# Reordering the opening of a step and ScalarE's exponents in a fused attention and feed-forward kernel

**Profiler page.** The page is one execution under the profiler, slowest core; times in us unless marked ns, Lnnn a source line. Parts: engine busy times, 40 slices in busy tenths (PEclk is TensorE's granted clock), DMA queues, the critical chain, the costliest instruction groups (busy, mean ns, idle before and its releaser), DMA issues.

```text
span 3367.9 us, 179889 instructions
## 1 busy us (share of the span) xinstructions
PE 3043.9 (90%) x71952; PEld 2471.9 (73%) x71952; DVE 2823.9 (84%) x5988; ACT 2762.6 (82%) x8799; POOL 2253.7 (67%) x2481
## 2 busy tenths in 40 slices
PE   6799999999999999999999999999999999999984
PEld 4477777777777777777777777777777777777773
DVE  4688888888888888888888888888888888888874
ACT  3488888888888888888888888888888888888882
POOL 2376676767667776666777666677766676676661
PEclk9899999999999999999999999999999999999996
DMA  2022111112111212111122111122211122211110
GB/s 88 10 60 50 51 50 49 53 53 68 47 51 51 54 53 68 47 47 51 54 59 68 47 47 47 49 59 54 69 47 47 47 54 54 71 51 47 47 48 25
DMA packets 112922, 175.90 MB, mean 52 GB/s; under 512 B 27280, under 2 KB 33680, under 8 KB 112784
## 3 DMA queue, kind: packets, MB, share of 16 engines
q1 hardware_dynamic: 112784, 174.41, 19.2%
HBM read 21.22 MB, written 2.10 MB: 7 GB/s over the span
## 4 chain that ended last, share of the span: by engine, by line
PE 46%; ACT 37%; issue 12%; POOL 3%; DVE 1%; DMA 0%; ACTq 0%; SPq 0%; POOLq 0%; DVEq 0%
ACT pr L1000 19%; PE ps L686 9%; PE pu L697 5%; PE pt L722 5%; ACT qT L1010 5%; PE px L782 5%; PE pu L699 4%; PE pu L698 4%; ACT sq L990 3%; PE px L805 3%; PE ps L679 3%; ACT L1000 3%; PE px L722 3%; ACT gl L1018 2%; ACT kT L1010 1%
## 5 line engine op out<-in xcount | busy, mean ns | idle before, releaser
L581 POOL TENSOR_TENSOR rt<-rt,rn 128x512 f32<-128x512 f32 x768 | 777.4, 1043 | 272.0 <-DVE rn L1204 270.9
L1000 ACT ACTIVATE pr<-ps,mx 128x64 f32<-128x64 f32 x3072 | 916.6, 341 | 1.6 <-DVE mx L1210 0.4
L1000 ACT ACTIVATION_READ_ACCUMULATOR pr<-ps,mx 128x1 f32 x3072 | 722.7, 235 | 0.0
L571 POOL TENSOR_TENSOR rt<-rt,tmp 128x512 f32<-128x512 f32 x384 | 501.8, 1328 | 160.1 <-DVE tmp L1174 151.1
L1173 DVE TENSOR_TENSOR rt<-pu,tab 128x512 f32<-128x512 f32 x768 | 525.9, 685 | 97.5 <-ACT sq L990 93.3
L697 PE MATMUL pu<-w_hi,x_lo 128*128 128x512 f32 x1152 | 525.4, 456 | 12.7 <-POOL x_lo L508 7.3
L990 ACT ACTIVATE sq<-pu 128x512 f32<-128x512 f32 x768 | 448.0, 599 | 104.4 <-PE pu L699 79.1
L1174 DVE TENSOR_TENSOR tmp<-pu,tab 128x512 f32<-128x512 f32 x768 | 522.6, 681 | 0.0
L558 POOL TENSOR_TENSOR rt<-rt,tmp 128x512 f32<-128x512 f32 x384 | 480.4, 1272 | 5.0 <-DVE tmp L1174 5.0
L1181 DVE TENSOR_REDUCE ss<-sq 128x16 f32<-128x1024 f32 x384 | 465.4, 1212 | 3.0
L699 PE MATMUL pu<-w_hi,x_hi 128*128 128x512 f32 x1152 | 457.7, 397 | 0.0
(11 more groups left out here) (150 smaller groups left out, 6991.3 us busy)
## 6 DMA issues: line engine op xcount, KB each, us to landing
vw<-v SPq DMA_DIRECT2D x768, 64.0 KB
vw<-v SPq DMA_DIRECT2D x384, 128.0 KB
vwx<-v SPq DMA_DIRECT2D x384, 128.0 KB
w_in<-wqkv SPq DMA_DIRECT2D x20, 512.0 KB, 3.6
wo_s<-wo SPq DMA_DIRECT2D x6, 512.0 KB, 3.5
w_s<-w SPq DMA_DIRECT2D x7, 341.0 KB, 4.3
out<-x SPq DMA_DIRECT2D x8, 256.0 KB, 2.3
w_b<-w SPq DMA_DIRECT2D x6, 192.5 KB, 2.4
```

Of the source, the lines that this page charges most:

```text
L581: pool.tensor_tensor(r, r, per_head(rn[:, j % 2, c, :]), ALU.mult).then_inc(norm_done, 1)
L1000: e = act.activation(pr[:, j % 2, c, par, :], ps[:, par, c * SLOTS:(c + 1) * SLOTS], ACT.Exp, bias=mx[:, j % 2, par, c:c + 1], accum_out=r ...
```

**Starting point.**

| what | us |
|---|---|
| time, median of 3 runs | 3374.27 |
| the profiled execution's own time | 3369.72 |
| its span in the trace | 3367.9 |
| TensorE matmul busy | 3043.9 (90%) |
| VectorE busy | 2823.9 (84%) |
| ScalarE busy | 2762.6 (82%) |
| GpSimd busy | 2253.7 (67%) |
| an even step, 1612.34 to 1627.65 | 15.31 |
| TensorE / VectorE / ScalarE busy in it | 14.81 / 13.29 / 12.23 |
| an odd step, 1627.65 to 1644.88 | 17.23 |
| TensorE / VectorE / ScalarE busy in it | 15.57 / 14.69 / 15.72 |

**Reference program.**

```python
def attn_layer(x, Wqkv, qs, ksc, Wo):
    q, k, v = split(x @ Wqkv)                # 16 heads of 64
    q = l2norm(q) * qs;  k = l2norm(k) * ksc
    q = q * cos * scale + rotate_half(q) * sin * scale
    k = k * cos / scale + rotate_half(k) * sin / scale
    sim = where(mask, -max, einsum(q, k of own and previous window) * 8)
    return einsum(softmax(sim), v) @ Wo

def ffn_layer(x, g, bln, W1, b1, W2, b2):
    a, gate = split(layernorm(x, g, bln) @ W1 + b1)
    return a * gelu(gate) @ W2 + b2

for i in range(6):
    x = attn_layer(shift_tokens(x), ...) + x
    x = ffn_layer(shift_tokens(x), ...) + x
```

**Patch.** On TensorE the transposes of the output move to the front of a step, the scores follow in one piece for all eight head pairs, and the transposes of the probabilities come after them. On ScalarE, in steps with gates, two exponents of the first half stand before the gates, where four stood; one comes behind the gates as before, and five, where three were, come later with the others of that half. In all steps the evacuation of the queries moves ahead of the last three exponents of the second half.

```diff
--- before.py
+++ after.py
@@ -851,14 +851,12 @@
                 pair = i + (j % 2 - 3) // 2
                 f = i - 3
                 pos = (((i + (2 * B - 3)) >> 1) & (B - 1)) * SKEW + ((i + 1) & 1) * PART
-                if has[2]:
-                    score(at[2], t - 2, part, start, LOW)
                 if has[4]:
                     turn_output(t - 4, has[2])
+                if has[2]:
+                    score(at[2], t - 2, part, start, range(PAIRS))
                 if has[3]:
                     turn_probabilities(at[3], t - 3, part)
-                if has[2]:
-                    score(at[2], t - 2, part, start, HIGH)
                 if has[0]:
                     pe.wait_ge(x_split, t + 1)
                     project(j, t, part, (0, 1))
@@ -1051,12 +1049,12 @@
                 early = part == "first" and j == 1
                 gated = not even and fed[1]
                 if has[2]:
-                    exponents(at[2], t - 2, 0, range(4) if gated else range(PAIRS))
+                    exponents(at[2], t - 2, 0, range(2) if gated else range(PAIRS))
                 if gated:
                     for c in range(FC):
                         gate(f, c)
                 if gated and has[2]:
-                    exponents(at[2], t - 2, 0, range(4, 5))
+                    exponents(at[2], t - 2, 0, range(2, 3))
                 if early:
                     square(j, t, part, (2, 3))
                 if has[1]:
@@ -1070,11 +1068,13 @@
                 if even and fed[1]:
                     round_normed(f)
                 if gated and has[2]:
-                    exponents(at[2], t - 2, 0, range(5, PAIRS))
+                    exponents(at[2], t - 2, 0, range(3, PAIRS))
                 if has[2]:
-                    exponents(at[2], t - 2, 1)
+                    exponents(at[2], t - 2, 1, range(5))
                 if has[1]:
                     turned(at[1], t - 1, (2, 3))
+                if has[2]:
+                    exponents(at[2], t - 2, 1, range(5, PAIRS))
                 if has[1]:
                     if part != "first" or j > 1:
                         act.wait_ge(vs_done[j % 2], copied(g * 2 + (j - 2) // 2))
```

**Outcome.** About level: a run takes 0.31% less time than it did.

| | before | after |
|---|---|---|
| median of 7 runs, us | 3373.03 | 3360.16 |
| lowest to highest, us | 3368.98 to 3374.85 | 3359.32 to 3366.41 |
| span of the profiled execution, us | 3367.9 | 3359.5 |

The ratio is 0.9969, with a 95% interval of 0.9959 to 0.998. That is 0.31% faster: 10 us by the ratio, 13 us by the medians. The forecast was 34 us.

A forecast was written before the change was run, and what follows sets the result against it. The prediction took a loop of TensorE and ScalarE to bound each step; 0.65 us won less 0.3 us lost left about 0.35 us per pair, times 96 pairs 34 us, so 3340 us, 8 in 10 between 3311 and 3362.

The forecast's parts named there:

- Gain at the even opening: Opening the even step on TensorE: output's transposes run beside the last three exponents, so projections come about 0.65 us sooner.
- Loss at the odd opening: Opening the odd step: with transposes first, TensorE waits for `o`, and the whole opening begins about 0.3 us later.
- The net per pair: Per even and odd step: of 0.65 us about 0.35 us is left, and ScalarE starts and ends that much earlier.
- The sum: Whole kernel: 96 pairs x 0.35 us = 34 us less, 3374 - 34 = 3340 us.
- The gates' earlier place: Earlier gates release VectorE and TensorE sooner, but ScalarE's own sum stays; counted as nothing.
- strongest way to slower: Even opening gains nothing, its transposes waiting anyway; odd opening loses 0.3 us per pair: about 3403 us; slower given 0.08.

**Why the prediction was wrong.**

The direction was right and the size was three times too large: 34 us forecast, 10 us by the ratio (13 us by the medians) measured. The main cause of the small result is that the change wins at one kind of step and loses at the other. Applied to the openings of even steps alone, the new order took 36 us off; applied to odd steps alone, it added 27 us, because TensorE there waits for `o`, VectorE's normalised output. By the medians the two sum to 9 us won, by the ratios to 6; the whole change measured 13 and 10.

- Gain at the even opening, the term that was mis-sized: the forecast held that the output's transposes, 0.65 us, leave the path by running beside the last three exponents. The place and the mechanism were right, and the transposes do run there. The size failed: the chain of work shortened by 0.45 us in the traces, and with even openings alone the median pair of an even and an odd step by 0.48 us. The forecast took the transposes' share of the chain as what would be freed. But the probabilities' transposes, no longer right behind them, went from 0.50 to 0.64 us. And ScalarE's last operation ahead of the scores is now an exponent with its accumulator's read instead of the queries' evacuation: the scores start 0.58 us after ScalarE goes on to the values, where they started 0.45 us after it.
- Loss at the odd opening: about 0.3 us was forecast, from `o` ending 0.23 us after the scores had started. It held: from the even step's projections to the odd step's the time grew from 15.3 to 15.6 us, and with odd openings alone the pairs were 0.19 to 0.33 us longer. That `o` is the cause was shown by computing it 0.46 us sooner on VectorE and changing nothing else: TensorE's wait fell from 0.74 to 0.28 us and the kernel took 3325.1 us, 35 us less than the change.
- The net per pair, forecast at 0.35 us, is therefore a difference of two like terms, and the miss of 0.17 to 0.20 us in the first took half of it. Pairs of after alternate between 32.22 and 32.36 us where they took 32.51, so about 0.22 us is left.
- The sum multiplied that by 96 pairs, as if the first ones behaved like the rest. This step failed too: 96 x 0.22 would be 21 us, and the span fell by 8.4. The starts of `xg`, an operation of VectorE that comes once per pair, show where most of it was lost, first before, then after:

```profile
244.66 0.47 DVE L1245 SCALAR_TENSOR_TENSOR xg<-xc,ln_s,px 128x256 f32<-128x256 f32 x1
...
277.22 0.47 DVE L1245 SCALAR_TENSOR_TENSOR xg<-xc,ln_s,px 128x256 f32<-128x256 f32 x1
...
310.61 0.47 DVE L1245 SCALAR_TENSOR_TENSOR xg<-xc,ln_s,px 128x256 f32<-128x256 f32 x1
```

```profile
247.12 0.47 DVE L1245 SCALAR_TENSOR_TENSOR xg<-xc,ln_s,px 128x256 f32<-128x256 f32 x1
...
282.95 0.48 DVE L1245 SCALAR_TENSOR_TENSOR xg<-xc,ln_s,px 128x256 f32<-128x256 f32 x1 [0.57 <-PE px L813]
...
318.87 0.47 DVE L1245 SCALAR_TENSOR_TENSOR xg<-xc,ln_s,px 128x256 f32<-128x256 f32 x1
```

  The pipeline's start up to the first `xg` took 2.5 us longer and the first two pairs 5.8 us longer, 8.3 us in all; from there to the end the kernel after is 16.7 us shorter. In the stretch from 247 to 283 us the granted clock was 0.95, where the kernel before had 1.00. The trace of after also shows TensorE standing idle among its scores with no releaser named, as here:

```profile
258.26 0.32 PE L686 MATMUL ps<-kT,qT 64*32 64x64 f32 x9 [1.48 <-issue]
...
277.04 0.32 PE L686 MATMUL ps<-kT,qT 64*32 64x64 f32 x8 [1.99 <-issue]
```

  Among the scores or ahead of the probabilities' transposes there are five such pauses over 0.6 us from 240 to 335 us, 7.4 us in sum, where the kernel before has two of 1.3 us in sum. The kernels with one kind of opening moved have 4.5 to 5.3 us of them, all with both kinds moved 7.1 to 7.5 us, and the gates' move alone 1.0 us; so they come with the new order and are not the luck of one trace. In all eight traces each of these pauses ends 1.2 to 1.6 us after a packet of instructions has landed on DMA queue q8. That queue brings packets in the first 344 us and again from 3200 us on, and none between. So it is likely that TensorE waits there for its own code on the loop's first passage; no run tested that.
- The gates' earlier place, with two exponents ahead of them on ScalarE instead of four, was counted as nothing, as ScalarE's sum stays. Inside the change this held: without it the kernel measured a ratio of 0.9954 with an interval from 0.9941 to 0.9968, so no gain of the change comes from it. By itself it is not free: alone it made the kernel 79 us slower, in pairs where TensorE's clock fell, and not through ScalarE's sum.
- The forecast's strongest way to slower, that the even opening gains nothing while the odd one loses, gave 3403 us. The even opening did gain; with the odd openings alone, which is that case by construction, the kernel took 3398.5 us.

**What to carry to other kernels.**

Before work is moved ahead of a wait, look at its own input at every place where the code runs: the same two lines served two kinds of step, and in one of them the input was 0.3 us late. Where a gain is the difference of two terms of like size, an error in one of them weighs more in the difference: here 0.2 us of 0.65 was half of the 0.35 left. So such a change is better made only where it wins; at the even openings alone it gave 36 us. The time that leaves a chain is not the removed instruction's duration; its neighbours' overlaps and the last semaphore ahead of what follows have to be read as well.

**What the runs showed of the hardware that was not expected.**

Releasing an engine earlier can slow the kernel. With the gates alone moved ahead of two exponents on ScalarE, TensorE's idle time before the even opening grew from 1.35 to 1.90 us, and its clock then fell to half for about 3.4 us in some 60 of 92 pairs, at 1.25 us a pair: 33.8 us for 32.5. In 14 pairs the same idle time left it full. In the repeating part of the kernel before, no pair with 1.35 us of idle time there lost its clock; it fell only behind idle times of 2.0 to 2.3 us. After the change, with 1.03 and 0.29 us around the output's transposes, the pair shown kept a granted clock of 1.00. The Trainium skill, "TensorE: Matmul & The Clock Gate", section "What's actually happening", says that the gate's default is the low clock and that activity releases it; the traces before and with the gates alone moved agree in direction, as in their repeating parts 0.50 of the clock was granted only around idle times of 1.9 us and more, and they show the price in this kernel.
